# Gate and up products of a mixture of experts: split float32r products over the full array, or float32 products in two row tiles

## The chip, the cores and the metric

The kernel runs on all 8 cores of one Trainium2 chip. Each core works on 4 of the 32 images and needs nothing of the others. The time is device microseconds of the slowest core, from runs without a profile. Beside these runs there is one profiled execution, whose trace holds every instruction of every core. It has a time of its own.

## The reference, cut to what matters

The input is 32 images of 16 x 16 positions with 64 channels. First each position is normalised over its channels. From the normalised image a 64 x 64 covariance is pooled through five Newton-Schulz steps to 64 numbers, which go through two small convolutions (only the middle tap acts on a 1 x 1 image) and a sigmoid to a gate per channel. The gated image is added to the input. Then every position is a token for a mixture of 16 experts with 2 chosen:

```
x = x + sigmoid(conv2(relu(conv1(pool(ln(x)))))) * ln(x)
t = ln(tokens(x))
logits = t @ gate_w + gate_b              # 64 -> 16
dispatch = top-2 of softmax(logits), renormalised, others 0
h1 = t @ w1[e];  h2 = t @ w2[e]           # 64 -> 128, all 16 experts
out = sum over e of dispatch[e] * ((silu(h1) * h2) @ w3[e])   # 128 -> 64
x = x + out
```

All of it is float32, and every expert is computed for every token.

## The kernel before, in words

A core has two pairs of images (`PAIRS`, index c or q). A pair has 512 tokens (`TOK`), held as 128 partitions of 4 token blocks (`J`), and for the experts transposed: tokens along the free axis in `xst`.

**Precision.** The products of the experts and the logits are float32r. To keep float32 accuracy, tokens and weights are split into a rounded high part and the rest. The tokens' 64 channels are stacked as high and low part on 128 partitions (`xhl`, transposed to `xst`), and the weights, loaded twice into `w1_raw` and `w2_raw` on both halves of the partitions, are rounded to `w1h`, `w2h` and split to `w1l`, `w2l`. A product of an expert is then two float32r products over 128 rows: high weights by both token parts, and low weights by both token parts (`expand`, L776 and L777). Rounding is on ScalarE (stage ROUND, L412), splitting on GpSimd (SPLIT, L333). Eight groups of 4 experts and matrix are so prepared, five of them in the front part and three in the first expert steps (`LATE_ROUNDS`, `LATE_SPLITS`). The gate weights are split in the same way (SPLIT_GATE, L405 and L327). The tokens are rounded on ScalarE (HIGH, L393) and split on VectorE (LOW, L554).

**Order of the work.** `PLACES` gives each stage a place for pair 0 and pair 1; every engine walks the same sorted order and does its own part of each stage. Behind it comes the loop over 16 expert steps (`STEPS`: 2 pairs x 8), each with two experts. The token stages of the second pair are not in the front part but follow the step that `LATE` names: statistics at step 0, centring and normalising at 1, HIGH and LOW at 2, TOKENS at 3, LOGITS at 4. TensorE has a few products that only keep it busy (`WARM_AFTER`, L751: six after POOLED of pair 1, one after CONV1 of pair 1, two after TOKENS of pair 0).

**A step.** TensorE: four products per expert into the banks of gate (0, 1) and up (2, 3), then the projections of the step before (`project`, L789): two float32 products with 64 output rows each, one expert in the lower and one in the upper half of a bank. An expert's banks are free when its gating of the step before is done (`hidden_made`). ScalarE: SiLU of the gate (L425). VectorE: SiLU times up (L591), and the projection times the dispatch (L604, `weigh`; in steps 2 to 8 two steps behind, then one step). GpSimd: the sum over experts (L339, L342).

**Dispatch.** Logits (L741) get their bias in two halves on VectorE (L561, L563), then top 8, places and shares, and GpSimd weighs them (L321, L324). TensorE transposes the dispatch behind the first expert of step 1 (`AT_DISPATCH`, L761), ScalarE copies it to `dT` after that expert's SiLU (L416), SP writes it to DRAM (L278) and reads it back spread over partitions in three parts for each expert of a pair (L283). The first weighing waits for the first part.

**DMA.** All transfers are issued by SP: the two pairs of images, w1 and w2 in three loads of 4, 4 and 8 experts for each half of the partitions (`W_LOADS`, L263), with the convolution weights between them, then gate weights, bias and w3.

The front part that leads to the steps is, for pair 0 and 1 in turn: statistics (L457), inverse deviation by `pow` on GpSimd (L307), normalising (L475), transposes (L653), covariance (L667), the Newton steps on two 64 x 64 tiles at once (L644), pooling, convolutions (L710, L720), gating and residual (L535, L539), then the tokens: statistics, L315, normalising (L475), HIGH, LOW, TOKENS (L731, four transposes), KEEP_TOKENS (L396, L557), LOGITS.

Of the kernel before, what the change touches and what calls it, by code (L numbers as in the profile page):

```python
# [23 lines left out]
P = 128  # L24
# [9 lines left out]
W_PARTS = 4  # L34
W_EXPERTS = E // W_PARTS
W_LOADS = ((0, 4), (4, 8), (8, 16))
W_LOAD_OF = (0, 1, 2, 2)
# [18 lines left out]
          "TOKEN_AGGREGATE": (178,), "TOKEN_INVERSE": (185,), "TOKEN_CENTRE": (185,), "TOKEN_NORMALISE": (194,), "HIGH": (200,),  # L56
          "LOW": (205,), "TOKENS": (212,), "KEEP_TOKENS_LEFT": (218,), "KEEP_TOKENS_RIGHT": (218,), "LOGITS": (224,), "KEEP_LOGITS": (233,),
          "TOP": (238,), "PLACES": (243,), "SHARE": (248,), "FIRST": (251,), "WEIGHTS": (256,), "SPLIT_GATE": (165,), "ROUND": (44, 45, 75, 95, 131), "SPLIT": (59, 67, 80, 100, 133)}

LATE = {"TOKEN_STATS": 0, "TOKEN_AGGREGATE": 0, "TOKEN_INVERSE": 0, "TOKEN_CENTRE": 1, "TOKEN_NORMALISE": 1, "HIGH": 2, "LOW": 2,  # L60
        "TOKENS": 3, "KEEP_TOKENS_LEFT": 3, "KEEP_TOKENS_RIGHT": 3, "LOGITS": 4, "KEEP_LOGITS": 4, "TOP": 4, "PLACES": 5, "SHARE": 5,
        "FIRST": 5, "WEIGHTS": 3}
LATE_ROUNDS = {0: (5, 6), 1: (7,)}
LATE_SPLITS = {0: (5, 6, 7)}
# [12 lines left out]
def build(nc, x, conv_w1, conv_b1, conv_w2, conv_b2, gate_w, gate_b, ffn_w1, ffn_w2, ffn_w3, out):  # L77
# [6 lines left out]
    with ExitStack() as ctx:  # L84
# [3 lines left out]
        def sem(name):  # L88
# [12 lines left out]
        w2h = sb("w2h", [P, E, HID], F32R)  # L101
        w2l = sb("w2l", [P, E, HID], F32R)
        w3 = sb("w3", [HID, E, C])
        gw = sb("gw", [P, E])
        gw_parts = sb("gw_parts", [P, 2, E], F32R)
# [7 lines left out]
        ident_r = sb("ident_r", [P, P], F32R)  # L113
# [37 lines left out]
        xhl = sb("xhl", [P, PAIRS, J, 2, C], F32R)  # L151
        xst = sb("xst", [P, PAIRS, TOK], F32R)
        lg_high = sb("lg_high", [P, PAIRS, J, E])
# [21 lines left out]
        w1_in, w2_in = ([[sem(f"{name}_in{i}_{h}") for h in range(2)] for i in range(len(W_LOADS))] for name in ("w1", "w2"))  # L175
        w3_in, gb_in, cb1_in, cb2_in = sem("w3_in"), sem("gb_in"), sem("cb1_in"), sem("cb2_in")
        gw_in, cw1_in, cw2_in = ([sem(f"{name}_in{h}") for h in range(2)] for name in ("gw", "cw1", "cw2"))
        ident_zeroed, ident_ready, consts, eye_made, eyes_made, table_loaded = (
            sem("ident_zeroed"), sem("ident_ready"), sem("consts"), sem("eye_made"), sem("eyes_made"), sem("table_loaded"))
        w_rounded, w_split, gw_split = sem("w_rounded"), sem("w_split"), sem("gw_split")  # L180
# [21 lines left out]
        token_stats_made, token_moments_made, token_spread_made, token_rstd_made, token_normalised, high_made, low_made = (  # L202
            sem("token_stats_made"), sem("token_moments_made"), sem("token_spread_made"), sem("token_rstd_made"), sem("token_normalised"),
            sem("high_made"), sem("low_made"))
        xhl_T, xst_left, xst_right = sem("xhl_T"), sem("xst_left"), sem("xst_right")
        logits_made, logits_half, logits_kept, top_made, place_made, gap_made, share_tanh_made, share_made, first_found, first_weighed, dispatch_made = (
            sem("logits_made"), sem("logits_half"), sem("logits_kept"), sem("top_made"), sem("place_made"), sem("gap_made"), sem("share_tanh_made"),
# [41 lines left out]
        def logits_psum(c):  # L249
            return bank[4 * c + 3][:, 0:J * 2 * E].rearrange("p (j two e) -> p j two e", two=2, e=E)  # L250
# [6 lines left out]
        def _(sp):  # L257
            for c in range(PAIRS):
                sp.dma_start(xs[:, c, :], x_v[:, c, :]).then_inc(x_in[c], 16)
            for i, (low, high) in enumerate(W_LOADS):  # L260
                for raw, w, arrived in ((w1_raw, ffn_w1, w1_in), (w2_raw, ffn_w2, w2_in)):
                    for h, part in enumerate(halves):
                        sp.dma_start(raw[part, low:high, :], w[low:high].rearrange("e c h -> c e h")).then_inc(arrived[i][h], 16)  # L263
                if i == 1:
                    sp.dma_start(cb1[0:P:HALF, :], conv_b1.partition_broadcast(2)).then_inc(cb1_in, 16)
                    sp.dma_start(cb2[0:P:HALF, :], conv_b2.partition_broadcast(2)).then_inc(cb2_in, 16)
                    for h, part in enumerate(halves):
                        sp.dma_start(cw1[part, :], conv_w1[1, 1, :, :]).then_inc(cw1_in[h], 16)
                    for h, part in enumerate(halves):
                        sp.dma_start(cw2[part, :], conv_w2[1, 1, :, :]).then_inc(cw2_in[h], 16)  # L270
            for h, part in enumerate(halves):
                sp.dma_start(gw[part, :], gate_w).then_inc(gw_in[h], 16)
# [18 lines left out]
        def _(pool):  # L291
# [9 lines left out]
            def stage_of(stage, c):  # L301
# [23 lines left out]
                elif stage == "SPLIT_GATE":  # L325
                    pool.wait_ge(gw_split, 1)
                    nc.gpsimd.tensor_tensor(gw_parts[:, 1, :], gw[:], gw_parts[:, 0, :].bitcast(F32), ALU.subtract).then_inc(gw_split, 1)  # L327
                elif stage == "SPLIT":

                    raw, high, low = ((w1_raw, w1h, w1l), (w2_raw, w2h, w2l))[c % 2]  # L330
                    part = parts[c // 2]
                    pool.wait_ge(w_rounded, c + 1)
                    nc.gpsimd.tensor_tensor(low[:, part, :], raw[:, part, :], high[:, part, :].bitcast(F32), ALU.subtract).then_inc(w_split, 1)  # L333
# [12 lines left out]
            for n in range(STEPS - LAST_STEPS):  # L346
                for stage, c in late:
                    if LATE[stage] == n:
                        stage_of(stage, c)
                for c in LATE_SPLITS.get(n, ()):  # L350
                    stage_of("SPLIT", c)
                accumulate(n)

        @block.scalar
        def _(act):
            def stage_of(stage, c):
# [32 lines left out]
                elif stage == "HIGH":  # L389
                    for i in range(2):  # L390
                        act.wait_ge(token_normalised, 2 * c + i + 1)
                        own = slice(i * J // 2, (i + 1) * J // 2)
                        nc.scalar.activation(xhl[:, c, own, 0, :], tn[:, c, own, :], ACT.Copy).then_inc(high_made, 1)  # L393
                elif stage == "KEEP_TOKENS_LEFT":
                    act.wait_ge(xhl_T, 2 * c + 1)
                    nc.scalar.activation(xst[:, c, 0:TOK // 2], kept_tokens(c, 0), ACT.Copy).then_inc(xst_left, 1)  # L396
                elif stage == "SHARE":

                    act.wait_ge(gap_made, c + 1)
                    nc.scalar.activation(share_tanh[:, c, :], gap[:, c, :], ACT.Tanh, scale=0.5).then_inc(share_tanh_made, 1)  # L400

                elif stage == "SPLIT_GATE":
                    for h in range(2):
                        act.wait_ge(gw_in[h], 16)
                    nc.scalar.activation(gw_parts[:, 0, :], gw[:], ACT.Copy).then_inc(gw_split, 1)  # L405
                elif stage == "ROUND":

                    raw, high, arrived = ((w1_raw, w1h, w1_in), (w2_raw, w2h, w2_in))[c % 2]
                    part = parts[c // 2]
                    for h in range(2):  # L410
                        act.wait_ge(arrived[W_LOAD_OF[c // 2]][h], 16)
                    nc.scalar.activation(high[:, part, :], raw[:, part, :], ACT.Copy).then_inc(w_rounded, 1)  # L412
# [452 lines left out]
```

## Time and profile before

| | us |
|---|---|
| runs without a profile: median of 3 (lowest to highest) | 89.86 (89.69 to 90.24) |
| the profiled execution's own time | 89.97 |
| span of its slowest core, from its first to its last instruction | 88.2 |
| spans of the eight cores | 85.6 to 88.2 |

| engine | busy us | share of the span | instructions |
|---|---|---|---|
| PE (TensorE products) | 76.2 | 86% | 403 |
| PEld (TensorE weight loads) | 46.8 | 53% | 403 |
| DVE (VectorE) | 59.7 | 68% | 192 |
| ACT (ScalarE) | 33.4 | 38% | 85 |
| POOL (GpSimd) | 35.6 | 40% | 61 |

The profile tells of the slowest core, core 5, where nothing else is said. A line number L776 is that of the kernel printed above. Products are pipelined and their ends are modelled, so the distance from start to start says more than a duration. "<-" behind an idle time names what ended it.

### The profile page before, as it was taken

What the parts mean: (1) busy time and instruction counts of PE and PEld (TensorE: products, weight loads), DVE (VectorE), ACT (ScalarE), POOL (GpSimd) and SP (SyncE); (2) the same over time, 40 slices, a digit from 0 to 9 for tenths busy, and PEclk for the clock granted to TensorE, in tenths of its full rate; (3) what the DMA queues carried; (4) which work ended last, traced back from release to release, by engine and by line L of the source; (5) the groups of instructions that cost most, each with busy time, mean ns of one, the idle gap of its engine ahead of it and who ended that gap; (6) DMA issues with size and microseconds to landing.
All of it is one profiled execution on the core that took longest, in us unless ns stands there. A gap on an engine that the chain in (4) does not pass through costs nothing.

```text
span 88.2 us, 1385 instructions; the slowest of 8 cores (85.6 to 88.2 us)
## 1 busy us (share of the span) xinstructions
PE 76.2 (86%) x403; PEld 46.8 (53%) x403; DVE 59.7 (68%) x192; ACT 33.4 (38%) x85; POOL 35.6 (40%) x61
## 2 busy tenths in 40 slices
PE   0008599999999999979799999999999999999980
PEld 0004457689847876516366465446546546644580
DVE  5629795442856569995786996858666675687650
ACT  6006491752123069554161453253335225225000
POOL 5053878514160030992041549155505325325000
PEclk9999999999999999999999999999999999999998
DMA  1777239891000000127999200035999500000011
GB/s 37 117 211 194 58 98 229 174 213 27 0 0 0 0 0 4 22 59 201 217 201 218 55 7 0 15 102 83 242 216 215 95 0 7 0 0 0 14 46 59
DMA packets 9967, 7.57 MB, mean 86 GB/s; under 512 B 3176, under 2 KB 7912, under 8 KB 9960
## 3 DMA queue, kind: packets, MB, share of 16 engines
q1 hardware_dynamic: 9960, 7.49, 37.6%
q8 instruction: 3, 0.05, 0.3%
q14 instruction: 4, 0.03, 0.1%
HBM read 7.16 MB, written 0.33 MB: 85 GB/s over the span
## 4 chain that ended last, share of the span: by engine, by line
PE 68%; DMA 11%; DVE 10%; issue 3%; ACT 3%; POOL 2%; SPq 1%; DVEq 0%; ACTq 0%; POOLq 0%
PE bank L789 16%; PE bank L776 15%; PE bank L777 13%; PE bank L644 8%; DMA xs<-in_x 6%; PE bank L751 5%; DMA disp<-dispatch 4%; PE bank L809 3%; DMA dispatch<-dT 2%; DVE xn L475 2%; POOL rstd L307 2%; PE bank L741 1%; PE bank L731 1%; DVE o_buf L619 1%; PE bank L720 1%
## 5 line engine op out<-in xcount | busy, mean ns | idle before, releaser
L425 ACT ACTIVATE s_buf<-bank 128x512 f32<-128x512 f32 x32 | 19.1, 598 | 24.6 <-PE bank L777 24.6
L591 DVE TENSOR_TENSOR g_buf<-s_buf,bank 128x512 f32<-128x512 f32 x32 | 21.5, 685 | 8.5 <-ACT s_buf L425 7.6
L342 POOL TENSOR_TENSOR acc<-acc,t_buf 128x512 f32<-128x512 f32 x10 | 12.9, 1288 | 14.0 <-DVE t_buf L604 13.9
L789 PE MATMUL bank<-g_buf,w 128*64 128x512 f32 x64 | 17.3, 617 | 0.6 <-DVE t_buf L604 0.6
L776 PE MATMUL bank<-xst,w1h 128*128 128x512 f32 x32 | 14.9, 466 | 0.6 <-DVE g_buf L591 0.6
L776 PE MATMUL bank<-xst,w2h 128*128 128x512 f32 x32 | 13.2, 412 | 0.0
L777 PE MATMUL bank<-xst,w1l 128*128 128x512 f32 x32 | 13.1, 410 | 0.0
L604 DVE TENSOR_TENSOR t_buf<-bank,disp 128x512 f32<-128x512 f32 x16 | 10.9, 687 | 3.2 <-PE bank L789 1.9
L777 PE MATMUL bank<-xst,w2l 128*128 128x512 f32 x32 | 13.1, 408 | 0.0
L776 PEld LDWEIGHTS bank<-xst,w1h 128*128 128x128 f32 x32 | 6.4, 201 | 10.6 <-DVE g_buf L591 7.9
L653 PE MATMUL bank<-ident,xn 128*128 128x128 f32 x4 | 1.6, 448 | 7.9 <-DVE xn L475 7.9
L777 PEld LDWEIGHTS bank<-xst,w2l 128*128 128x128 f32 x32 | 6.3, 197 | 1.6
L776 PEld LDWEIGHTS bank<-xst,w2h 128*128 128x128 f32 x32 | 6.3, 197 | 1.5
L777 PEld LDWEIGHTS bank<-xst,w1l 128*128 128x128 f32 x32 | 6.5, 202 | 0.8
L789 PEld LDWEIGHTS bank<-g_buf,w 128*64 128x64 f32 x64 | 3.2, 134 | 6.2 <-issue 5.8
L339 POOL TENSOR_TENSOR acc<-t_buf 128x512 f32<-128x512 f32 x2 | 2.6, 1280 | 8.9 <-DVE t_buf L604 8.9
L333 POOL TENSOR_TENSOR w1l<-w_raw,w1h 128x512 fp32r<-128x512 f32 x4 | 5.1, 1277 | 2.0 <-ACT w1h L412 2.0
L333 POOL TENSOR_TENSOR w2l<-w_raw,w2h 128x512 fp32r<-128x512 f32 x4 | 5.2, 1288 | 1.1 <-ACT w2h L412 1.1
L653 PEld LDWEIGHTS bank<-ident,xn 128*128 128x128 f32 x4 | 0.9, 230 | 8.1 <-issue 7.0
L751 PE MATMUL bank<-w1h 128*128 128x512 f32 x9 | 4.9, 679 | 0.0
L307 POOL TENSOR_TENSOR rstd<-spread,minus_half 128x2 f32<-128x2 f32 x4 | 2.8, 708 | 4.7 <-DVE spread L466 4.7
L315 POOL TENSOR_TENSOR rstd<-spread,minus_half 128x2 f32<-128x2 f32 x4 | 2.8, 720 | 3.9 <-DVE spread L466 3.9
(120 smaller groups left out, 98.9 us busy)
## 6 DMA issues: line engine op xcount, KB each, us to landing
disp<-dispatch SPq DMA_DIRECT2D x4, 640.0 KB, 9.2
w_raw<-in_L_ffn_w SPq DMA_DIRECT2D x8, 128.0 KB, 4.2
w_raw<-in_L_ffn_w SPq DMA_DIRECT2D x4, 256.0 KB, 6.5
disp<-dispatch SPq DMA_DIRECT2D x4, 256.0 KB, 5.2
w<-in_L_ffn_w SPq DMA_DIRECT2D x1, 512.0 KB, 6.2
disp<-dispatch SPq DMA_DIRECT2D x4, 128.0 KB, 3.0
xs<-in_x SPq DMA_DIRECT2D x2, 128.0 KB, 3.5
out<-o_buf SPq DMA_DIRECT2D x2, 128.0 KB, 1.7
```

Of the source, the lines that this page charges most:

```text
L307: nc.gpsimd.tensor_tensor(rstd[:, c, own], spread[:, c, own], minus_half[:, own], ALU.pow).then_inc(rstd_made, 1)
L315: nc.gpsimd.tensor_tensor(rstd[:, c, own], spread[:, c, own], minus_half[:, own], ALU.pow).then_inc(token_rstd_made, 1)
L333: nc.gpsimd.tensor_tensor(low[:, part, :], raw[:, part, :], high[:, part, :].bitcast(F32), ALU.subtract).then_inc(w_split, 1)
L342: nc.gpsimd.tensor_tensor(acc[:, q, :], acc[:, q, :], t_buf[:, n % T_BUFS, :], ALU.add).then_inc(accumulated, 1)
L425: nc.scalar.activation(s_buf[:, e, :], ps_h1[e][:, :], ACT.Silu).then_inc(silu_done, 1)
L591: nc.vector.tensor_tensor(g_buf[:, n % 2, e, :], s_buf[:, e, :], ps_h2[e][:, :], ALU.mult).then_inc(hidden_made, 1)
L604: nc.vector.tensor_tensor(t_buf[:, n % T_BUFS, :], ps_y[n % 2][:, :], disp[:, q, k, :], ALU.mult).then_inc(weighed, 1)
L644: last = nc.tensor.matmul(to[image, :], left[image, :], right[image, :], start=start, stop=stop)
L751: nc.tensor.matmul(bank[3][:, 0:W_EXPERTS * HID], w1h[:, 0, :], w1h[:, parts[0], :].rearrange("p e h -> p (e h)"), start=True, stop=True)
L776: nc.tensor.matmul(to[e][:, :], high[:, i, :], xst[:, q, :], start=True, stop=False)
L777: nc.tensor.matmul(to[e][:, :], low[:, i, :], xst[:, q, :], start=False, stop=True).then_inc(made, 1)
L789: last = nc.tensor.matmul(ps_y[n % 2][part, :], w3[:, 2 * (n % EP) + e, :], g_buf[:, n % 2, e, :], start=True, stop=True)
```

## The change

Gate and up weights are loaded once into one tile `w12`: w1 on partitions 0 to 63, w2 on 64 to 127. Tokens are no longer rounded and split: the normalised tokens `tn` are multiplied, in float32, with the identity, once for each half of the output partitions, so that `xst` holds the same 64 channels in both halves. An expert is then two float32 products of 64 rows, the gate from the lower and the up from the upper half. ROUND, SPLIT, SPLIT_GATE, HIGH and LOW are gone on all engines, the logits become float32 products of 64 rows into two other banks, with one addition of the bias for each bank, and the step's first wait on the logits is gone. The weights come in two loads of 8 experts per matrix behind the convolution weights, and the warm-up products are float32 products of 128 columns with the identity. The removed stage code and names of tiles are left out below.

```diff
-W_PARTS = 4
+W_PARTS = 2
 W_EXPERTS = E // W_PARTS
-W_LOADS = ((0, 4), (4, 8), (8, 16))
-W_LOAD_OF = (0, 1, 2, 2)
...
-        w1_raw = sb("w1_raw", [P, E, HID])
-        w2_raw = sb("w2_raw", [P, E, HID])
-        w1h = sb("w1h", [P, E, HID], F32R)
-        w1l = sb("w1l", [P, E, HID], F32R)
...
+        w12 = sb("w12", [P, E, HID])
...
+        xst = sb("xst", [P, PAIRS, TOK])
...
-        def logits_psum(c):
-            return bank[4 * c + 3][:, 0:J * 2 * E].rearrange("p (j two e) -> p j two e", two=2, e=E)
+        def logits_psum(h):
+            return bank[6 + h][:, 0:J // 2 * E].rearrange("p (j e) -> p j e", e=E)
...
             for h, part in enumerate(halves):
-                sp.dma_start(gw[part, :], gate_w).then_inc(gw_in[h], 16)
+                sp.dma_start(cw1[part, :], conv_w1[1, 1, :, :]).then_inc(cw1_in[h], 16)
+            for h, part in enumerate(halves):
+                sp.dma_start(cw2[part, :], conv_w2[1, 1, :, :]).then_inc(cw2_in[h], 16)
+            for i, own in enumerate(parts):
+                for part, w, arrived in ((halves[0], ffn_w1, w1_in), (halves[1], ffn_w2, w2_in)):
+                    sp.dma_start(w12[part, own, :], w[own].rearrange("e c h -> c e h")).then_inc(arrived[i], 16)
...
-                    nc.vector.tensor_tensor(lg_high[:, c], logits_psum(c)[:, :, 0, :], gb[:].unsqueeze(1).broadcast_to([P, J, E]), ALU.add).then_inc(logits_half, 1)
-                    dve.wait_ge(logits_half, c + 1)
-                    nc.vector.tensor_tensor(lg[:, c], logits_psum(c)[:, :, 1, :], lg_high[:, c], ALU.add).then_inc(logits_kept, 1)
+                    for h in range(2):
+                        last = nc.vector.tensor_tensor(lg[:, c, h:J:2, :], logits_psum(h), gb[:].unsqueeze(1).broadcast_to([P, J // 2, E]), ALU.add)
+                    last.then_inc(logits_kept, 1)
...
                         if j % 2 == 0:
-                            pe.wait_ge(low_made, 2 * c + j // 2 + 1)
-                        last = nc.tensor.transpose(tokens_psum(c, j).bitcast(F32R),
-                                                   xhl[:, c, j, :, :].rearrange("p two c -> p (two c)"), ident_r[:])
+                            pe.wait_ge(token_normalised, 2 * c + j // 2 + 1)
+                        for part in halves:
+                            last = nc.tensor.matmul(tokens_psum(c, j)[part, :], tn[:, c, j, :], ident[:], start=True, stop=True)
...
+                    if c == 0:
+                        pe.wait_ge(conv1_kept, PAIRS)
+                        pe.wait_ge(pooled_kept, PAIRS)
                     for j in range(J):
-                        last = nc.tensor.matmul(logits_psum(c)[:, j].rearrange("p two e -> p (two e)"), xst[:, c, j * P:(j + 1) * P],
-                                                gw_parts[:].rearrange("p two e -> p (two e)"), start=True, stop=True)
+                        last = nc.tensor.matmul(logits_psum(j % 2)[:, j // 2, :], xst[0:C, c, j * P:(j + 1) * P], gw[:], start=True, stop=True)
...
-                    nc.tensor.matmul(bank[3][:, 0:W_EXPERTS * HID], w1h[:, 0, :], w1h[:, parts[0], :].rearrange("p e h -> p (e h)"), start=True, stop=True)
+                    nc.tensor.matmul(bank[3][:, 0:P], ident[:], ident[:], start=True, stop=True)
...
                     if q == 0 and i % W_EXPERTS == 0:
-                        pe.wait_ge(w_split, 2 * (i // W_EXPERTS + 1))
+                        for arrived in (w1_in, w2_in):
+                            pe.wait_ge(arrived[i // W_EXPERTS], 16)
                     if n:
                         pe.wait_ge(hidden_made, 2 * n + e - 1)
-                    elif e:
-
-                        pe.wait_ge(logits_kept, 1)
-                    for to, high, low, made in ((ps_h1, w1h, w1l, h1_made), (ps_h2, w2h, w2l, h2_made)):
-                        nc.tensor.matmul(to[e][:, :], high[:, i, :], xst[:, q, :], start=True, stop=False)
-                        nc.tensor.matmul(to[e][:, :], low[:, i, :], xst[:, q, :], start=False, stop=True).then_inc(made, 1)
+                    for to, rows, made in ((ps_h1, halves[0], h1_made), (ps_h2, halves[1], h2_made)):
+                        nc.tensor.matmul(to[e][:, :], w12[rows, i, :], xst[rows, q, :], start=True, stop=True).then_inc(made, 1)
```

## Rows read from the trace of the kernel before

**Rows 1.** The page's chain that ended last, share of the span by engine.

```profile
PE 68%; DMA 11%; DVE 10%; issue 3%; ACT 3%; POOL 2%; SPq 1%; DVEq 0%; ACTq 0%; POOLq 0%
```

**Rows 2.** Timeline of TensorE, one step: start us, us, engine, line, operation, tiles, count.

```profile
62.83 0.50 PE L776 MATMUL bank<-xst,w1h 128*128 128x512 f32 x1
63.16 0.40 PE L777 MATMUL bank<-xst,w1l 128*128 128x512 f32 x1
...
64.57 0.39 PE L777 MATMUL bank<-xst,w2l 128*128 128x512 f32 x1
64.89 0.65 PE L789 MATMUL bank<-g_buf,w 128*64 128x512 f32 x2
65.37 0.60 PE L789 MATMUL bank<-g_buf,w 128*64 128x512 f32 x2
65.90 0.50 PE L776 MATMUL bank<-xst,w1h 128*128 128x512 f32 x1
```

**Rows 3.** Costliest groups of the page, VectorE: busy us, mean ns, idle before.

```profile
L591 DVE TENSOR_TENSOR g_buf<-s_buf,bank 128x512 f32<-128x512 f32 x32 | 21.5, 685 | 8.5 <-ACT s_buf L425 7.6
...
L604 DVE TENSOR_TENSOR t_buf<-bank,disp 128x512 f32<-128x512 f32 x16 | 10.9, 687 | 3.2 <-PE bank L789 1.9
```

**Rows 4.** Cores: span and mean granted clock, cores 4 and 5.

```profile
core 4: 86.4 us, clock 1.000
core 5: 88.2 us, clock 0.997
```

**Rows 5.** Timeline of TensorE on core 1, first expert step.

```profile
28.59 0.63 PE L776 MATMUL bank<-xst,w2h 128*128 128x512 f32 x1
29.02 0.63 PE L777 MATMUL bank<-xst,w2l 128*128 128x512 f32 x1
```

**Rows 6.** Timeline of VectorE and GpSimd, core 5, normalisation halves and a split.

```profile
9.49 1.26 POOL L333 TENSOR_TENSOR w1l<-w_raw,w1h 128x512 fp32r<-128x512 f32 x1
9.55 1.34 DVE L475 TENSOR_TENSOR xn<-xn,rstd 128x128 f32<-128x128 f32 x1 [0.29 <-POOL rstd L307]
...
36.55 2.56 DVE L475 TENSOR_TENSOR tn<-tn,rstd 128x128 f32<-128x128 f32 x2
```

**Rows 7.** Timeline of VectorE on core 6, the same half.

```profile
8.65 0.29 DVE L475 TENSOR_TENSOR xn<-xn,rstd 128x128 f32<-128x128 f32 x1 [0.29 <-POOL rstd L307]
```

**Rows 8.** Windows, core 1: busy of PE, PEld, DVE, ACT, POOL; granted clock; DMA.

```profile
28.00:29.00 1.00, 1.00 (x3) 0.73 (x3) 0.90 (x9) 0.00 (x0) 0.00 (x0) 0.50 0.00 0
```

**Rows 9.** Timeline of TensorE, core 5, the front of the expert steps.

```profile
27.06 0.74 PE L731 MATMUL bank<-ident_r,xhl 128*128 128x128 f32 x4
27.61 1.18 PE L751 MATMUL bank<-w1h 128*128 128x512 f32 x2
...
28.65 0.80 PE L741 MATMUL bank<-gw_parts,xst 128*128 128x32 f32 x3
29.29 0.77 PE L776 MATMUL bank<-xst,w1h 128*128 128x512 f32 x1
```

**Rows 10.** Timeline of ScalarE, VectorE and TensorE, core 5, dispatch copy to projection 2.

```profile
33.77 0.59 ACT L425 ACTIVATE s_buf<-bank 128x512 f32<-128x512 f32 x1
34.25 0.26 ACT L416 ACTIVATE dT<-bank 64x128 f32<-64x128 f32 x1
...
41.66 0.69 DVE L604 TENSOR_TENSOR t_buf<-bank,disp 128x512 f32<-128x512 f32 x1 [0.96 <-issue]
...
42.50 1.08 PE L789 MATMUL bank<-g_buf,w 128*64 128x512 f32 x4 [0.60 <-DVE t_buf L604]
```

**Rows 11.** The chain in order of time: start us, us, what; second pair.

```profile
43.58 0.47 PE bank L731 x4
...
46.99 0.55 PE bank L741 x4
```

**Rows 12.** Timeline of VectorE, first statistics of the second pair, cores 5 and 4.

```profile
6.06 0.60 DVE L457 BATCH_NORM_STATS2 stats<-xs 128x6 f32<-128x64 f32 x4 [1.59 <-DMA xs<-in_x]
...
4.20 0.60 DVE L457 BATCH_NORM_STATS2 stats<-xs 128x6 f32<-128x64 f32 x4
```

More of the change, by code:

```diff
@@ L55 @@
           "RELU": (152, 196), "CONV2": (156, 201), "TANH": (161, 205), "GATED": (163, 209), "RESIDUAL": (168, 222), "TOKEN_STATS": (172,),
[L56 to L60, printed above, removed]
+          "TOKEN_AGGREGATE": (178,), "TOKEN_INVERSE": (185,), "TOKEN_CENTRE": (185,), "TOKEN_NORMALISE": (194,), "TOKENS": (212,), "KEEP_TOKENS_LEFT": (218,), "KEEP_TOKENS_RIGHT": (218,), "LOGITS": (224,), "KEEP_LOGITS": (233,),
+          "TOP": (238,), "PLACES": (243,), "SHARE": (248,), "FIRST": (251,), "WEIGHTS": (256,)}
+LATE = {"TOKEN_STATS": 0, "TOKEN_AGGREGATE": 0, "TOKEN_INVERSE": 0, "TOKEN_CENTRE": 1, "TOKEN_NORMALISE": 1,
         "TOKENS": 3, "KEEP_TOKENS_LEFT": 3, "KEEP_TOKENS_RIGHT": 3, "LOGITS": 4, "KEEP_LOGITS": 4, "TOP": 4, "PLACES": 5, "SHARE": 5,
         "FIRST": 5, "WEIGHTS": 3}
-LATE_ROUNDS = {0: (5, 6), 1: (7,)}
-LATE_SPLITS = {0: (5, 6, 7)}
 WARM_AFTER = {("POOLED", 1): 6, ("CONV1", 1): 1, ("TOKENS", 0): 2}
@@ L259, in _ @@
                 sp.dma_start(xs[:, c, :], x_v[:, c, :]).then_inc(x_in[c], 16)
[L260 to L270, printed above, removed]
-            for h, part in enumerate(halves):
-                sp.dma_start(gw[part, :], gate_w).then_inc(gw_in[h], 16)
+            for h, part in enumerate(halves):
+                sp.dma_start(cw1[part, :], conv_w1[1, 1, :, :]).then_inc(cw1_in[h], 16)
[4 more added lines that the diff above has]
+                    sp.dma_start(w12[part, own, :], w[own].rearrange("e c h -> c e h")).then_inc(arrived[i], 16)
+            sp.dma_start(cb1[0:P:HALF, :], conv_b1.partition_broadcast(2)).then_inc(cb1_in, 16)
+            sp.dma_start(cb2[0:P:HALF, :], conv_b2.partition_broadcast(2)).then_inc(cb2_in, 16)
+            sp.dma_start(gw[:, :], gate_w).then_inc(gw_in, 16)
             sp.dma_start(gb[:, :], gate_b.partition_broadcast(P)).then_inc(gb_in, 16)
@@ L324, in stage_of @@
                     nc.gpsimd.tensor_tensor(dtok[:, c].rearrange("p e j -> p j e"), first[:, c, 0], first[:, c, 1], ALU.add).then_inc(dispatch_made, 1)
[L325 to L333, printed above, removed]
             def accumulate(n):
@@ L349, in _ @@
                         stage_of(stage, c)
-                for c in LATE_SPLITS.get(n, ()):
-                    stage_of("SPLIT", c)
                 accumulate(n)
@@ L388, in stage_of @@
                     nc.scalar.activation(tanh_rows[:, c, :], act_matrix(c, 0, C), ACT.Tanh, scale=0.5).then_inc(tanh_made, 1)
[L389 to L393, printed above, removed]
                 elif stage == "KEEP_TOKENS_LEFT":
-                    act.wait_ge(xhl_T, 2 * c + 1)
+                    act.wait_ge(tn_T, 2 * c + 1)
                     nc.scalar.activation(xst[:, c, 0:TOK // 2], kept_tokens(c, 0), ACT.Copy).then_inc(xst_left, 1)
@@ L400, in stage_of @@
                     nc.scalar.activation(share_tanh[:, c, :], gap[:, c, :], ACT.Tanh, scale=0.5).then_inc(share_tanh_made, 1)
[L402 to L412, printed above, removed]
             def keep_dispatch(q):
@@ L437, in _ @@
                         stage_of(stage, c)
-                for c in LATE_ROUNDS.get(n, ()):
-                    stage_of("ROUND", c)
         @block.vector
@@ L549, in stage_of @@
                     normalise(c, tn[:, c], token_rstd_made, token_normalised)
-                elif stage == "LOW":
-                    for i in range(2):
-                        dve.wait_ge(high_made, 2 * c + i + 1)
-                        own = slice(i * J // 2, (i + 1) * J // 2)
-                        nc.vector.tensor_tensor(xhl[:, c, own, 1, :], tn[:, c, own, :], xhl[:, c, own, 0, :].bitcast(F32), ALU.subtract).then_inc(low_made, 1)
                 elif stage == "KEEP_TOKENS_RIGHT":
-                    dve.wait_ge(xhl_T, 2 * c + 2)
+                    dve.wait_ge(tn_T, 2 * c + 2)
                     nc.vector.tensor_copy(xst[:, c, TOK // 2:TOK], kept_tokens(c, 1)).then_inc(xst_right, 1)
@@ L813, in _ @@
             pe.wait_ge(ident_ready, 1)
-            pe.wait_ge(eyes_made, 6)
+            pe.wait_ge(eyes_made, 5)
             for stage, c in order:
```

32 lines of the change are left out of this document (11 added, 21 removed).

## The prediction, made before the result was known

> **What bounds the kernel now.** I read the chain of waits first, then the costliest groups, then the timeline of one step. The chain that ends last is TensorE's for 68% of the span [rows 1], and from projection 2 at 42.50 [rows 10] it stays there; before that it runs through the dispatch and its way over DRAM. So the question is what a step costs TensorE, and what moves that projection. In a steady step [rows 2] the eight rounded-weight products start 0.235 us apart (63.16 to 64.57 is six spacings), the two expert projections run as two pairs of passes, 0.48 apart, and each change between the array's shapes costs about 0.1. The step repeats after 65.90 - 62.83 = 3.07 us. VectorE needs two gated products and one weighing of 0.69 each, 2.06 in all [rows 3], so TensorE is the bound there. The reader is to see in rows 2 that a float32 product is two passes, and that the projections of both experts start together and pass together.
>
> The profiled execution took 89.97 us: 88.2 of span on core 5 [rows 4] and 1.77 around it. The median shown is 89.86; I keep the 1.77.
>
> **Expert steps.** Removed: eight float32r products, 8 x 0.235 = 1.88 us a step. Added: four float32 products of 64 rows, two side by side, each of two passes over 512 columns: four passes per step. The rows bound a pass from both sides: 0.48 from pass to pass in a projection, which holds a first weight load [rows 2], and 0.427, twice a product's columns alone, since a float32r product takes 0.43 at the lower clock [rows 5] and so at least 0.213 at the upper. I take 0.44, as later loads can go in behind running passes, as they do between the eight products now. That is 4 x 0.44 = 1.76, 0.12 less per step (bounds -0.17 and +0.04). The two changes of shape stay. Gate and up now end together, some 0.1 + 0.88 + 0.16 after the step's start (load, two passes, and what the rows of 65.37 show a pass to last beyond its columns); SiLU 0.59 and gating 0.69 end at 2.4. The next step wants that buffer at 2.95, so nothing waits, and 0.5 us is the cover left.
>
> That two tiles run together when they differ in rows alone is not in this trace; the projections [rows 2] differ in columns. The Trainium skill, "TensorE: Matmul & The Clock Gate", section "Measured speedup vs the span model", gives 3.07 times for four row tiles, not four. By it such a pair would take longer than one product, which is rival B; no row here shows it.
>
> **Rounding and splitting.** ScalarE's rounding and GpSimd's splits of the weights go, mostly from beside other work. One place is on the path: VectorE's last half of the first normalisation took 1.34 us at 9.55, while a split ran on GpSimd from 9.49 [rows 6]; on core 6 the same half took 0.29 [rows 7]. The pooling chain behind it starts 1.05 us earlier. Bounds: 0, if something else is late by then, and -1.3. Later splits stretch the second pair's normalisation to 2.56 for two halves [rows 6]; that loss stands ahead of a wait for dispatch data and gives nothing by itself. HIGH and LOW give nothing either: the token transposes stood behind the second convolution on TensorE.
>
> **Tokens and logits on TensorE.** Here the clock is low: on core 1 the granted clock reads 0.50 [rows 8], the 1.2 GHz level, where a product of 512 columns takes 0.43 [rows 5], against 0.235 later. A float32 pass of 128 columns is then 2 x 0.43 / 4 = 0.213. TOKENS was four float32r transposes, 27.06 to 27.61 = 0.55 [rows 9]; it becomes eight passes in pairs, 1.71: +1.16. Bounds: +0.3 at the upper level, +1.4 if every pass shows a load as in rows 2. LOGITS loads 128 token columns as weights for a few output columns; three took 28.65 to 29.29, 0.213 each [rows 9]. It becomes two passes per block, eight for four: +0.85 (bounds 0, if loads of 64 rows take half, and +1.1). The nine warm-up products keep their number of column passes: 0 (bounds +-0.3).
>
> **The dispatch round trip.** The dispatch is transposed behind the first expert of step 1, and ScalarE does that expert's SiLU before it copies dT (33.77 and 34.25 [rows 10]). Until now the gate product came two products (0.47) before the up product, so this SiLU was nearly over when the transpose came; now both come together and dT is 0.45 later. Behind it on ScalarE waits only the next SiLU. From dT to the first weighing is 41.66 - 34.25 = 7.41; VectorE stood idle 0.96 before it, and projection 2 at 42.50 waited for it [rows 10]: no slack. The sum to dT is -1.05 + 1.16 + 0.85 + 0.45 = +1.41, and projection 2 moves by all of it.
>
> **After it.** The second pair's TOKENS and LOGITS, now 0.47 and 0.55 [rows 11], become eight passes each at the upper level, 0.107 each, 0.85: +0.38 and +0.30. Twelve steps are left, 12 x -0.12 = -1.44. Sum -0.76. Core 5 as it stands ends at 88.2 + 1.41 - 0.76 = 88.9.
>
> **Transfers.** Weights are loaded once, not into both halves, and behind the small convolution weights. Core 5 was the slowest as its second input was there only at 6.06; core 4 used it at 4.20 [rows 12] and spans 86.4 [rows 4]. Without weight traffic in its first microseconds I expect most of that lag to go; what SP now issues later, the expert weights, is needed first in step 0 at 29.29 [rows 9]. On core 4 the same terms act; if 0.5 of the +1.41 falls into slack there, which I estimate as half of core 5's idle 0.96, it comes to 86.4 + 0.91 - 0.76 = 86.6. The slowest of eight lies between 86.6 and 88.9; half of the present spread over core 4 (1.8) gives 87.5. With 1.77: 89.3 us.
>
> **The rivals.**
> A, slower: weight loads show in every pass. Each pass then costs the 0.48 of rows 2, a step 4 x 0.48 - 1.88 = +0.04 in place of -0.12, and over the 14 steps at the upper clock 2.2 us are missing: 91.5. For it: that is the only spacing of such passes in the trace. Against it: the float32r products hide loads of the same width. From 0.47 per pass on, it decides.
> B, much slower: the two row tiles share a pass only in part. Every tenth not shared costs 14 x 4 x 0.044 = 2.5 us; with none shared it is 114. For it: no row shows such a pair. Against it: pairs that differ in columns share all. By the skill's ratio above, 4 / 3.07, three tenths would not be shared: 96.7.
> C, faster: the front does not grow. If the clock is up by then, or half the rows load in half the time, TOKENS adds 0.3 and LOGITS nothing: 1.7 less, 87.6. For it: TOKENS now streams four times the column passes, so TensorE idles less. Against it: on core 5 LOGITS took 0.213 a block directly after products as dense.
> D, the lighter traffic does not bring the input earlier, so the queue change does nothing: 88.9 + 1.77 = 90.7.
>
> **How the numbers follow.** Forecast 0.40, C 0.25, A 0.15, D 0.12, B 0.08. The forecast's own range is 88.4 to 90.3. For 8 in 10 the range goes from 87.3, a little below C, to 91.7, just above A; B and the ends stay out. A measurement of this kernel tells about 1% from no change, so no change means 88.96 to 90.76. Faster: C and a third of the forecast, 0.25 + 0.13 = 0.38. Same: the rest of the forecast and two thirds of D, 0.27 + 0.08 = 0.35. Slower: A, B and the rest of D, 0.15 + 0.08 + 0.04 = 0.27.
>
> **What would show it.** In the profile after, gate and up passes start within 0.01 us of each other and the next pair 0.43 to 0.45 later; a steady step repeats after about 2.95; all halves of the normalisation take 0.29; TOKENS and LOGITS of the first pair take about 1.7 each; on a core with a late input dT stands about 1.4 later. If the pairs start one after the other, or passes are 0.48 apart, the forecast is wrong on the slow side; if TOKENS and LOGITS take half of that, on the fast side.

## The result and the profile after

The changed kernel took 91.77 us (median of 10 runs, 90.89 to 93.77) and the kernel before 89.73 (median of 10, 88.93 to 90.24): 1.019 times as long, with an interval of 1.015 to 1.024. Forecast was 89.3, so 0.6 faster was expected and some 2 slower came. The ratio leaves out four of the ten executions, in which a lower granted clock disturbed single cores; by it the change stands at 91.5. The profiled execution took 90.88, 89.1 of it span and 1.78 around it, so it is one of the shorter ones.

The first view is the span of each core [rows 4]. Before, the eight lay within 85.6 to 88.2; now they lie 5 us apart.

```profile
core 0: 84.1 us, clock 1.000
core 1: 89.1 us, clock 0.990
...
core 4: 89.0 us, clock 0.999
core 5: 84.2 us, clock 0.999
```

The timeline of TensorE for one step of core 1 answers to [rows 2]. Each row of L720 is a gate pass and an up pass of 64 rows that run together.

```profile
58.56 0.70 PE L720 MATMUL bank<-xst,w 64*128 64x512 f32 x2
59.09 0.59 PE L720 MATMUL bank<-xst,w 64*128 64x512 f32 x2
59.52 0.59 PE L720 MATMUL bank<-xst,w 64*128 64x512 f32 x2
...
60.47 0.65 PE L732 MATMUL bank<-g_buf,w 128*64 128x512 f32 x2
...
61.48 0.70 PE L720 MATMUL bank<-xst,w 64*128 64x512 f32 x2
```

The step is 61.48 - 58.56 = 2.92 against 3.07, and the pairs are 0.43 apart. So the steps became shorter, and the time was lost elsewhere. Core 4 is the best core to look for it, since in both executions its input was there at the same time (4.20 before, 4.23 after) and its first step ran at the pace of the lower clock level. First TensorE before, from TOKENS to projections 2 to 6:

```profile
25.85 0.74 PE L731 MATMUL bank<-ident_r,xhl 128*128 128x128 f32 x4
26.39 1.18 PE L751 MATMUL bank<-w1h 128*128 128x512 f32 x2
27.37 0.87 PE L741 MATMUL bank<-gw_parts,xst 128*128 128x32 f32 x4
28.08 0.77 PE L776 MATMUL bank<-xst,w1h 128*128 128x512 f32 x1
...
40.74 1.08 PE L789 MATMUL bank<-g_buf,w 128*64 128x512 f32 x4
...
44.15 1.08 PE L789 MATMUL bank<-g_buf,w 128*64 128x512 f32 x4
...
47.67 1.08 PE L789 MATMUL bank<-g_buf,w 128*64 128x512 f32 x4
...
50.73 1.08 PE L789 MATMUL bank<-g_buf,w 128*64 128x512 f32 x4
...
53.91 1.08 PE L789 MATMUL bank<-g_buf,w 128*64 128x512 f32 x4
```

The same core after, to projection 2. The last product of LOGITS (29.39) now stands behind the first of the step.

```profile
24.82 1.97 PE L678 MATMUL bank<-ident,tn 128*64 128x128 f32 x16
26.72 1.22 PE L697 MATMUL bank<-ident 128*128 128x128 f32 x4
27.87 1.67 PE L690 MATMUL bank<-gw,xst 64*128 64x16 f32 x7
29.18 1.22 PE L720 MATMUL bank<-xst,w 64*128 64x512 f32 x1
29.39 0.37 PE L690 MATMUL bank<-gw,xst 64*128 64x16 f32 x1
29.60 5.09 PE L720 MATMUL bank<-xst,w 64*128 64x512 f32 x11
...
43.12 1.08 PE L732 MATMUL bank<-g_buf,w 128*64 128x512 f32 x4 [1.28 <-DVE t_buf L550]
```

Timelines of ScalarE and VectorE on core 4, the dispatch copy and the first weighing, before:

```profile
33.30 0.27 ACT L416 ACTIVATE dT<-bank 64x128 f32<-64x128 f32 x1
...
39.54 0.68 DVE L604 TENSOR_TENSOR t_buf<-bank,disp 128x512 f32<-128x512 f32 x1
```

and after:

```profile
35.22 0.26 ACT L370 ACTIVATE dT<-bank 64x128 f32<-64x128 f32 x1
...
42.28 0.69 DVE L550 TENSOR_TENSOR t_buf<-bank,disp 128x512 f32<-128x512 f32 x1 [2.02 <-DMA disp<-dispatch]
```

The reader is to see that TOKENS starts 1.03 earlier and projection 2 comes 2.38 later, and that projection 2, which on this core waited for nothing before, now waits 1.28 for the weighing. The weighing's own row says more: before, VectorE came to it without idle time, straight from other work; now it stands idle for 2.02 until the dispatch data is there.

Behind projection 2 core 1, the slowest, shows what became of the second half:

```profile
43.20 1.08 PE L732 MATMUL bank<-g_buf,w 128*64 128x512 f32 x4 [1.47 <-DVE t_buf L550]
44.08 1.07 PE L678 MATMUL bank<-ident,tn 128*64 128x128 f32 x16
...
47.00 1.08 PE L732 MATMUL bank<-g_buf,w 128*64 128x512 f32 x4
48.01 0.95 PE L690 MATMUL bank<-gw,xst 64*128 64x16 f32 x7
...
50.81 1.08 PE L732 MATMUL bank<-g_buf,w 128*64 128x512 f32 x4
...
54.19 1.08 PE L732 MATMUL bank<-g_buf,w 128*64 128x512 f32 x4 [0.38 <-DVE t_buf L550]
...
56.26 0.30 PE L707 MATMUL bank<-ident,dtok 128*64 128x128 f32 x1
...
57.55 0.65 PE L732 MATMUL bank<-g_buf,w 128*64 128x512 f32 x2
```

The four intervals from projection to projection are 3.80, 3.81, 3.38 and 3.36; on core 4 before they were 3.41, 3.52, 3.06 and 3.18. Here 1.18 is lost, and the rest up to the end (31.55 against 32.49) gives 0.94 back.

VectorE shows the two gains that were forecast for the front: on core 1 the last half of the first normalisation [rows 6], and on core 5 the second pair's input [rows 12].

```profile
8.75 0.29 DVE L426 TENSOR_TENSOR xn<-xn,rstd 128x128 f32<-128x128 f32 x1 [0.29 <-POOL rstd L289]
...
4.36 0.60 DVE L408 BATCH_NORM_STATS2 stats<-xs 128x6 f32<-128x64 f32 x4
```

Why are cores 0 and 5 five microseconds ahead? On core 5 the sixteen passes of TOKENS take 1.02 where core 4 takes 1.90:

```profile
24.09 1.09 PE L678 MATMUL bank<-ident,tn 128*64 128x128 f32 x16
25.11 0.71 PE L697 MATMUL bank<-ident 128*128 128x128 f32 x4
```

Cores 0 and 5 reach the pace of the 2.4 GHz level around the end of the warm-up products ahead of TOKENS. Cores 1, 4 and 6 run TOKENS, LOGITS and most of steps 0 and 1 at that of 1.2 GHz, and they end last.

On every core the end stands 45.9 to 46.0 behind projection 2, which starts between 38.24 (core 0) and 43.20 (core 1). So all of the spread is made ahead of it, and by two things: dT, which stands at 31.4 to 35.2 as the clock rises early or late, and the way from dT to the first weighing, which takes 5.90 to 8.05. Cores 3 and 7 show the second alone. The clock of both rises within LOGITS and dT stands at 33.52 and 33.79, but the way takes 8.05 on core 3 and 5.90 on core 7, and the spans are 88.3 and 86.4.

### The profile page after: what moved, and what is told of

It is laid out like the page before. It is cut to its first block, busy times and chain, and to the rows that moved or that the text cites. A ratio compares the mean times of both kernels' runs of the same rounds, so it can differ in the third digit from the quotient of the medians.

```text
span 89.1 us, 1413 instructions; the slowest of 8 cores (84.1 to 89.1 us)
## 1 busy us (share of the span) xinstructions
PE 78.0 (88%) x444; PEld 39.6 (44%) x444; DVE 54.1 (61%) x187; ACT 28.3 (32%) x72; POOL 24.9 (28%) x52
## 4 chain that ended last, share of the span: by engine, by line
PE 73%; DMA 12%; DVE 7%; ACT 2%; issue 2%; SPq 1%; DVEq 0%
PE bank L720 28%; PE bank L732 15%; PE bank L590 8%; PE bank L697 5%; DMA xs<-in_x 5%; DMA disp<-dispatch 4%; DMA dispatch<-dT 3%; PE bank L678 3%; PE bank L690 3%; PE bank L752 3%; ACT s_buf L379 2%; DVE g_buf L537 2%; DVE t_buf L550 1%; PE bank L613 1%; PE bank L599 1%
## 5 line engine op out<-in xcount | busy, mean ns | idle before, releaser
L720 PE MATMUL bank<-xst,w 64*128 64x512 f32 x128 | 34.3, 643 | 0.1
L720 PEld LDWEIGHTS bank<-xst,w 64*128 64x128 f32 x128 | 12.9, 194 | 16.9 <-DVE g_buf L537 12.7
L697 PE MATMUL bank<-ident 128*128 128x128 f32 x18 | 5.0, 448 | 0.0
L697 PEld LDWEIGHTS bank<-ident 128*128 128x128 f32 x18 | 4.1, 326 | 0.4 <-issue 0.3
L590 PE MATMUL bank<-cT 64*64 64x65 f32 (+1 forms) x32 | 3.8, 333 | 0.3 <-DVE cT L463 0.2
L469 DVE SCALAR_TENSOR_TENSOR cT<-bank,eye 128x64 f32<-128x64 f32 x6 | 1.4, 225 | 3.5 <-PE bank L590 3.5
L408 DVE BATCH_NORM_STATS2 stats<-xs 128x6 f32<-128x64 f32 x16 | 2.4, 213 | 1.6 <-DMA xs<-in_x 1.6
L690 PEld LDWEIGHTS bank<-gw,xst 64*128 64x128 f32 x16 | 2.7, 256 | 1.0 <-issue 1.0
L678 PE MATMUL bank<-ident,tn 128*64 128x128 f32 x32 | 3.0, 350 | 0.0
L690 PE MATMUL bank<-gw,xst 64*128 64x16 f32 x16 | 2.9, 318 | 0.0
```

The costliest lines, as they stand in the source:

```text
L590: last = nc.tensor.matmul(to[image, :], left[image, :], right[image, :], start=start, stop=stop)
L678: last = nc.tensor.matmul(tokens_psum(c, j)[part, :], tn[:, c, j, :], ident[:], start=True, stop=True)
L690: last = nc.tensor.matmul(logits_psum(j % 2)[:, j // 2, :], xst[0:C, c, j * P:(j + 1) * P], gw[:], start=True, stop=True)
L697: nc.tensor.matmul(bank[3][:, 0:P], ident[:], ident[:], start=True, stop=True)
L720: nc.tensor.matmul(to[e][:, :], w12[rows, i, :], xst[rows, q, :], start=True, stop=True).then_inc(made, 1)
```

## The experiments

Theory F: the longer front (TOKENS, LOGITS, the path to dT) moves projection 2 on cores with a late clock, and nothing behind it has slack. Rival T: the expert steps alone set the end. Rival C: where the clock rises decides. Rival S comes in with e6: once one piece is taken out, another wait takes over.

**e1_tokens.** After, with the tokens written twice by VectorE and transposed at full width.

```diff
-for part in halves:
-    last = nc.tensor.matmul(tokens_psum(c, j)[part, :], tn[:, c, j, :], ident[:], start=True, stop=True)
+last = nc.tensor.transpose(tokens_psum(c, j), tn[:, c, j].rearrange("p two c -> p (two c)"), ident[:])
```

> The changed kernel, but the tokens are written twice side by side and turned by four float32 transposes of 128 columns per pair, in place of eight passes in two column tiles. Theory F (what TensorE does at the lower clock ahead of the dispatch copy dT moves dT, and the way from dT to projection 2 has no slack, so it moves the end): TOKENS of the first pair falls from 1.9 us to 0.6 to 0.9, dT comes 1.0 to 1.3 earlier, and with 0.4 from the second pair the time falls from 91.8 to about 90.3. Rival T (the steps alone set the end): only the 0.4 of the second pair shows, 91.4. Rival C (the time of the slowest core follows when its clock rises, whatever the front costs): within 0.5 of 91.8, and the cores whose clock rises last keep spans near 89.

90.28 us, 1.013 times before (1.005 to 1.020). TOKENS takes 24.98 to 25.89 = 0.91 on core 0, at the pace of the lower level, in place of 1.90. The median is where F put it, but the interval still reaches that of after (1.015 to 1.024), so by itself it decides nothing.

**e2_logits.** After, with the gate weights on both halves and the blocks of LOGITS alternating between the row tiles.

```diff
-xst[0:C, c, j * P:(j + 1) * P], gw[:]
+xst[halves[j % 2], c, j * P:(j + 1) * P], gw[halves[j % 2], :]
```

> The changed kernel, but the four logits blocks of a pair run alternately in the lower and the upper row tile, so that two are side by side. Theory F: LOGITS of the first pair falls from 1.7 us to about 0.85, dT comes 0.85 earlier, with 0.4 of the second pair the time falls to about 90.5. Rival T: 91.4. If weight loads of two row tiles don't run side by side: LOGITS stays at 1.7 and the time at 91.8.

90.08 us, 1.011 (1.005 to 1.018). LOGITS takes 28.10 to 28.97 = 0.87 on core 0. As with e1: the median speaks for F, the interval touches that of after.

**e3_dispatch.** After, with the first dispatch transpose and its copy behind the second expert of step 0.

```diff
-AT_DISPATCH = (1, 7)
+AT_DISPATCH = ((0, 1), (7, 0))
```

> The changed kernel, but the first pair's dispatch is transposed and copied behind the second expert of step 0, not behind the first of step 1. Theory F: dT comes about 1.4 us earlier on cores with a late clock (its weights are made by then), TensorE's idle time ahead of projection 2 (1.5 us on the slowest core) goes, and the time falls to about 90.4. Rival T: TensorE's steps set the end, 91.8. Rival C: only cores with a late clock gain, and as they are the slowest, the time falls as in F; on cores with an early clock TensorE would wait for the weights and lose up to 1 us.

90.06 us, 1.005 (1.001 to 1.009). From the first expert product to dT it is 4.71 on core 4 (29.34 to 34.05) after 6.04, and projection 2 waits for nothing on any core. This interval lies clear of after's: an earlier dT moves the end with no product of the steps taken away, as F says and T does not.

**e4_split.** Before, with its first split of weights moved behind the first normalisation: the collision of [rows 6] taken out alone.

```diff
-"SPLIT": (59, 67, 80, 100, 133)
+"SPLIT": (63, 67, 80, 100, 133)
```

> The kernel before, with its first weight split on GpSimd moved behind the root of the first pair, out of the normalisation. Theory F: the normalisation half falls from 1.34 us to 0.29, the token transposes and dT come 1.0 earlier, and the time falls from 89.7 to about 88.7. Rival: the freed time is lost in a wait further on (the split now meets another operation of VectorE, or the dispatch data comes no earlier): 89.4 to 89.8.

88.29 us, 0.985 (0.980 to 0.991). The half that took 1.34 now takes 0.29 (VectorE on core 4):

```profile
8.50 0.29 DVE L475 TENSOR_TENSOR xn<-xn,rstd 128x128 f32<-128x128 f32 x1 [0.29 <-POOL rstd L307]
```

So what is taken out ahead of dT reaches the end in the kernel before too, and this gain could be had without the change.

**e5_weigh.** After, with the weighings of steps 2 and 3 ahead of the second pair's late routing work on VectorE.

```diff
+if 4 <= n <= EP:
+    weigh(n - 2)
 for stage, c in late:
...
-if 2 <= n <= EP:
+if 2 <= n < 4:
     weigh(n - 2)
```

> After, with VectorE's weighing of steps 2 and 3 put ahead of the second pair's late routing work (places, first, dispatch) in steps 4 and 5; nothing else moves. If the 0.38 that TensorE waited at projection 5 for a weighing behind that routing work (54.19 on core 1) is part of what kept the second half's gain small, that wait goes, and the run is 0.3 to 0.4 below after: 91.4. If the wait is made good elsewhere (the second pair's dispatch, now 0.7 later, ends last), the time stays at 91.8 or grows.

90.39 us, but its four runs lie between 88.14 and 93.24, and no ratio can be given. In the profile the wait is gone: on core 1 projection 5 follows projection 4 after 53.64 - 50.71 = 2.93 in place of 3.38. What that is worth by itself stays open.

**e6_all.** After with the edits of e1, e2, e3 and e5 together.

> After with four edits together: tokens transposed by four full-width products in place of eight passes' pairs, LOGITS alternating between the two row tiles, the first dispatch transpose behind the second expert of step 0, weighings ahead of the second pair's late routing work. Theory F (every microsecond ahead of dT on a core with a late clock moves the end, as nothing behind it has slack): the single edits took 1.5, 1.7 and 1.7 off 91.8; of tokens and dispatch, which both act ahead of dT, and logits the sum ahead of dT is about 0.7 + 0.8 + 0.8 = 2.3, behind it another 0.7 + 0.4: 88.4 or less, and faster than before. Rival T (the expert steps alone set the end): 91 to 92. Rival S (another wait, the dispatch data or VectorE, takes over after the first of these edits): no less than the best single one, 90.

87.37 us, 0.974 (0.961 to 0.988): faster than before and within what F expected. Rivals T and S fall.

**e7_nowarm, e8_warm.** After without warm-up products, and with 21 in place of nine.

```diff
-WARM_AFTER = {("POOLED", 1): 6, ("CONV1", 1): 1, ("TOKENS", 0): 2}
+WARM_AFTER = {}
```

> After without the nine warm-up products of TensorE, which compute nothing. Rival C (the place at which a core's granted clock goes from 0.50 to 1.00 decides the time of after): without them the clock is late on all cores, no core is near the 84 of cores 0 and 5, TOKENS and LOGITS run at the lower level everywhere, and the time is 92 to 94. Theory F alone (the added column passes decide, the clock only sets their size): the slowest core of after had a late clock already, so it changes little, 91.3 to 92.

> After with 21 warm-up products of TensorE in place of nine: 6 behind the first pooling, 9 behind the second, 2 behind the second pair's first small convolution, 4 behind TOKENS. Rival C: more cores have the granted clock at 1.00 before TOKENS, as cores 0 and 5 of after (span 84.1 and 84.2), and the slowest core falls by 1 to 4: 88 to 90.5. Theory F: on a core whose clock stays late the extra products stand ahead of CONV2 and LOGITS and cost up to 0.2 each: 92 to 93.

Without: 91.03 us, 1.017 (1.003 to 1.030), under the ranges of both theories. No core is near 84, as C says (spans 86.6 to 89.3), yet the time is no longer than after's. The reason is on TensorE (core 4): the second small convolution waits for its pooling and TOKENS starts at 23.85, where after had 24.82. The warm-up products themselves stood on the path, 0.97 of it.

```profile
22.73 0.38 PE L590 MATMUL bank<-pooled,cw 64*64 64x1 f32 x4 [2.48 <-DVE pooled L483]
...
23.85 1.97 PE L678 MATMUL bank<-ident,tn 128*64 128x128 f32 x16
```

With 21: 95.4 us (91.31 to 95.54), no ratio. Seven cores have the upper pace by TOKENS (16 passes in 1.02 on core 4), but TOKENS starts there at 28.93, 4.1 later. Neither theory's range held it. The early clock can be bought, but no gain shows: these seven cores span 88.8 to 90.4, no less than after's cores with a late clock (86.4 to 89.1), and the best run, 91.31, is about as long as after. Core 3 stays at the lower pace through TOKENS and LOGITS all the same, spans 93.8 and sets the time of this execution.

**e9_all_nowarm, e10_all_fewwarm.** The kernel of e6 without warm-up products, and with five, where TensorE waits anyway.

```diff
+WARM_AFTER = {("POOLED", 1): 4, ("TOKENS", 0): 1}
```

> The kernel with all four edits, and without the nine warm-up products. Theory F, as the run of after without them had it (TOKENS 0.9 to 1.2 earlier on the cores with a late clock, no core with an early one, the slowest no later): the slowest core's TOKENS, dT and end come earlier by 0.5 to 1, 86.4 to 86.9 after 87.4. Rival C (the early clock is what the warm-ups buy, and the slowest core needs it): dT later by 1 or more on every core, 88 to 89.

> The kernel with all four edits, with five warm-up products (four behind the second pooling, where TensorE waits for that pooling anyway, one behind TOKENS, where it waits for the copies of the tokens), and none between the two small convolutions. Theory F: the same front times as without any (TOKENS near 24.0 on cores with a late clock), and no later clock than with nine: 86.2 to 86.8. Rival C: 88 or more.

86.66 us, 0.966 (0.963 to 0.969), and 86.03, 0.960 (0.958 to 0.963), a little under F's range and the fastest kernel of all. Rival C, which wanted 88 or more in both, falls. TensorE of the latter, core 5:

```profile
22.93 0.38 PE L598 MATMUL bank<-pooled,cw 64*64 64x1 f32 x4 [0.47 <-DVE pooled L485]
...
24.05 1.17 PE L685 MATMUL bank<-ident,tn 128*128 128x128 f32 x4
25.02 0.64 PE L704 MATMUL bank<-ident 128*128 128x128 f32 x2
25.90 1.04 PE L697 MATMUL bank<-gw,xst 64*128 64x16 f32 x8 [0.24 <-issue]
26.74 3.79 PE L727 MATMUL bank<-xst,w 64*128 64x512 f32 x8
...
39.49 1.08 PE L739 MATMUL bank<-g_buf,w 128*64 128x512 f32 x4
```

No core has an early clock (spans 83.5 to 84.2), and the first expert product stands at 26.74, where after's core 4 had 29.18 and its core 5, with an early clock, 26.53.

**e11_before_moves, e12_before_moves_fewwarm.** Is it the changed products that win here, or only the moves? Before, with the split of e4, the moves of e3 and e5, and in e12 the five warm-up products as well.

> Before, with its four-product experts, rounding and splits, and three of the moves: the first split behind the first normalisation, the first dispatch transpose behind the second expert of step 0, weighings ahead of the second pair's late routing work. It takes the other moves out of the comparison with the kernel with all four edits (87.4). If the row tiles are worth their 0.15 in each of the 14 steps and nothing else differs by the end, 87.4 + 2 = 89.5 at most and no less than 88.3, what the split alone gave. If what before gained in its front is worth as much as that, 87 to 87.6, and the change of the products is worth nothing at all.

> Before with the three moves (88.6) and with five warm-up products in place of nine, none between the two small convolutions: the same front as the kernel of 86.0, with the four-product experts. If that front alone made the 86.0, this kernel comes to 86 to 87. If the row tiles of the experts and the single weight load are worth what they were between the two kernels with the moves (88.6 against 87.4), it comes to 87.2 to 88.5.

88.62 us, 0.989 (0.988 to 0.991), and 88.57, 0.991 (0.988 to 0.995), the latter just above its range. With those of the moves that both can have, and the same warm-up products, the changed kernel is 88.57 - 86.03 = 2.5 faster. Against e4, the fastest form of the kernel before, it is 88.29 - 86.03 = 2.3. In e12 dT stands at 31.48 on core 6, only 0.45 later than on core 5 of e10 (31.03). The earlier front is lost behind it on VectorE, while GpSimd splits the last weights. VectorE of e12, core 6:

```profile
34.53 1.53 DVE L469 TENSOR_TENSOR tn<-xs,moments 128x256 f32<-128x256 f32 x1
36.09 2.54 DVE L475 TENSOR_TENSOR tn<-tn,rstd 128x128 f32<-128x128 f32 x2
...
40.16 0.68 DVE L604 TENSOR_TENSOR t_buf<-bank,disp 128x512 f32<-128x512 f32 x1
```

GpSimd of e12, same core:

```profile
34.50 1.27 POOL L333 TENSOR_TENSOR w2l<-w_raw,w2h 128x512 fp32r<-128x512 f32 x1
35.73 1.47 POOL L333 TENSOR_TENSOR w1l<-w_raw,w1h 128x512 fp32r<-128x512 f32 x1
```

VectorE of e10, core 5:

```profile
35.43 0.76 DVE L505 TENSOR_TENSOR tn<-tc,rstd 128x256 f32<-128x256 f32 x2
...
37.90 0.68 DVE L556 TENSOR_TENSOR t_buf<-bank,disp 128x512 f32<-128x512 f32 x1
```

The normalisation takes 2.54 beside splits and 0.76 without, for twice the elements; the first weighing of e12 waits for no data but stands behind this work, 2.3 later, and projection 2 starts at 41.34 against 39.49. These 1.85 are most of the 2.5; behind it, with the shorter steps, core 6 takes 45.66 to its end (span 87.0) and core 5 of e10 takes 44.71. This division is read from the traces. No run moved the late splits, so it stays open how much of the 1.85 a kernel with split weights could win back.

## Why the prediction was wrong, point by point

The forecast's steps against core 4, the times from the rows above:

| term | forecast | measured |
|---|---|---|
| start of TOKENS | -1.05 | -1.03 |
| TOKENS (0.54, now 1.90) | +1.16 | +1.36 |
| two warm-ups behind it (0.98, now 1.15) | 0 | +0.17 |
| LOGITS (0.71; now 1.31 and 0.21 behind the first expert product) | +0.85 | +0.81 |
| first expert product to dT, without that 0.21 | +0.45 | +0.61 |
| sum to dT (33.30, now 35.22) | +1.41 | +1.92 |
| dT to the first weighing (6.24, now 7.06) | 0 | +0.82 |
| slack ahead of projection 2 on this core | -0.5 | -0.36 |
| behind projection 2 (45.66 to the end, now 45.88) | -0.76 | +0.22 |
| end (86.4 before) | 86.6 | 89.0 |

**Right.** The two row tiles share a pass in full (the step of 2.92 to 2.93 against 2.95 forecast, passes 0.43 apart against 0.44), so rivals A and B did not come about. That the time is close to A's 91.5 is chance: its sign, passes 0.48 apart, is not there. The Trainium skill, "TensorE: Matmul & The Clock Gate", section "Measured speedup vs the span model", gives 3.07 for four row tiles; no run here has four, and the loss that the prediction carried over from it to a pair does not show, as pairs of passes 0.43 apart take no longer than the bare columns of one pass (0.427). The collision's 1.05 came as forecast, and the second input is there at 4.2 to 5.3 on all cores (against D). But before, seven of the eight had it at 4.2 to 5.2 as well, so one execution of each does not show that the lighter traffic did it. LOGITS came as forecast by luck: the difference is right, but both sides of it were sized too long (1.70 and 0.85, measured 1.52 and 0.71). C was wrong for the cores that matter: TOKENS and LOGITS do cost little on cores 0 and 5, but slower cores decide.

**Wrong, first: the sum to dT was 0.51 too small.** TOKENS was counted as bare column passes of 0.213; a pair takes 0.24, +0.20, and no run separates what the rest is. The warm-up products were counted by their columns, and the copy to dT stood 0.16 later than the 0.45. e1, e2 and e3 each took one piece of the sum out. By the ratios, with 89.7 us to 1, they are worth (1.0193 - 1.0127) x 89.7 = 0.6, 0.7 and 1.3, the first two give or take 0.8 and the third 0.5. Only e3 shows it alone; with e5's edit, which has no price of its own, they are worth 4.0 together in e6, give or take 1.3, more than what the change had lost.

**Wrong, second: the way from dT to the first weighing was held constant.** It grew by 0.82 on core 4 and it is 5.90 to 8.05 over the eight cores of after (6.20 to 7.41 before). What it waits for is not the same either. The 6.24 before was set by VectorE's other work on this core, part of it stretched beside GpSimd's late splits. After, the splits are gone, and the last idle time ahead of the weighing ended with the dispatch data. The write of the dispatch to DRAM, from issue to landing on core 4, before and after:

```profile
dispatch<-dT SPq DMA_DIRECT2D x1, 32.0 KB, 1.8
...
dispatch<-dT SPq DMA_DIRECT2D x1, 32.0 KB, 2.5
```

Before it took 1.8 on all eight cores, and after it took 3.0, 2.5 and 2.5 on cores 1, 4 and 6, which end last. These three issue it at 35.2 to 35.5, when cores 0 and 5 have been reading theirs back since 33.6 and 33.9; whether that is the reason, no run shows. The slack that the prediction took from an idle time of core 5 was there on core 4 (0.36 of 0.5), and was not enough. What made the round trip longer is not settled: it differs between cores in each run, it is longest on core 3, which is not among the latest, and no experiment changed it alone.

**Wrong, third: the second half.** The prediction wanted -0.76 behind projection 2. The steps gave what was forecast: -0.94 for the last part. In the four intervals ahead of that, with 0.15 a step taken off, the second TOKENS cost 0.54 in place of 0.38, LOGITS 0.44 in place of 0.30, the transpose of the second dispatch 0.33, and the interval with the wait for a weighing 0.47 (0.38 of it idle in the trace); the last two were costed at nothing. The transpose of 128 rows stands between tiles of 64 rows, so the array's shape changes twice, which may be why; no run tests it. The weighing stood in VectorE's order behind the second pair's routing work, which earlier had fallen into TensorE's longer steps. e5 removed this wait, and e10, with the edits, has 84.2 - 39.49 = 44.71 behind projection 2: -0.95 against before's core 4, and -0.76 was forecast.

**Wrong, fourth: the slowest of eight.** The forecast put 0.9 on top of core 4 for the spread between cores and took the late input for its cause, although core 3 of before had its second input at 4.33 and spans 87.8, with 7.30 from dT to the first weighing. In after the spread follows the clock's rise and the round trip, and core 4 is itself among the last, 0.1 under core 1. This error was of the other sign and hid part of the first three. The runs' median lies another 0.9 above the profiled execution (0.6 by the ratio's 91.5).

## What to carry to other kernels

Price a change of precision where it first runs, not in the loop that it is made for: the steps gained 0.15 each, and three small stages ahead of one transfer, run once per pair at half the clock, took all of it and more. When a change lengthens a path without slack, look at once for what else stands on that path; moving one transpose and two weighings, packing two stages and dropping warm-up products turned 1.9% slower into 4.0% faster, where the kernel with split weights gained 1% from those of the moves that it can have, and 1.5% from its own split's move alone. A core that is lucky with its clock says nothing about the slowest of eight.

## What the runs showed of the hardware

Two float32 products of 64 rows, in different halves of the rows, run as one: four pairs of passes in 60.47 - 58.56 = 1.91. The clock column of the profile is not enough to tell the level of a stretch: in after it reads 1.00 on core 4 between 24 and 26 us, where TOKENS takes 1.90 against 1.02 on core 5, and the six pairs of expert passes from 29.18 on last 5.5 us, 0.9 each, against 0.43 in the steady step. That is the lower pace, as in [rows 5], where the column read 0.50 [rows 8]. The window below gives the busy time of PE, PEld, DVE, ACT and POOL, the granted clock and the DMA share of core 4:

```profile
24.00:26.00 2.00, 2.00 (x21) 1.76 (x22) 0.49 (x2) 0.24 (x2) 0.00 (x0) 1.00 0.00 0
```

GpSimd's elementwise work over 512 columns stretches VectorE's beside it: a half of a normalisation from 0.29 to 1.34, as e4 shows by moving the one away from the other, and a centring from 0.42 to 1.53 in e12.
